# Decoder stack on eight cores: narrow attention scores in 32-row groups, four score banks filled per stream, residual part of the norms as its own step

### Which function is being tuned?

```python
def attention(q_in, kv_in, W, mask, causal):              # one site
    Q, K, V = heads(q_in @ Wq + bq), heads(kv_in @ Wk + bk), heads(kv_in @ Wv + bv)
    energy = einsum('bhsk,bhtk->bhst', Q, K)
    # layer 0 only, no biases: a length for each sequence and head
    lengths = sum(energy[:, :, 0, :] != 0, axis=-1)
    energy = where(cols >= lengths, -inf, energy)
    energy = where(cols > rows, -inf, energy) if causal else energy
    p = softmax(energy / sqrt(dk))
    return einsum('bhst,bhtk->bhsk', p, V)                # layers 1 to 3: then @ Wo + bo

layer 0, 1: x = ln1(x + self(x));  x = ln2(x + cross(x, ctx));  x = ln3(x + ffn(x))
layer 2:    x = x + self(ln1(x));  x = x + cross(ln2(x), ctx);  x = x + ffn(ln3(x))   # rotary q and k
layer 3:    x = x + self(ln1(x));  x = x + cross(ln2(x), lnc(ctx));  x = x + moe(ln3(x))
```

### What does the change do?

- Narrow scores: the 128 feature rows are used as four groups of 32 (four heads each) and no longer as two of 64. The spread keys become `k4`, four copies and not eight (two by ACT, two by POOL), with a place of its own for each stream. A unit takes eight matmuls of 32 rows and 256 columns in place of four of 64 rows and 512 columns.
- `scores` becomes a step of a stream (two units) at wide and narrow sites alike. Each of the four banks now holds four heads of both units, and one mask matmul of 512 columns covers both units in a bank (the number of mask matmuls stays). The step waits until both units of the stream before have been read, and `shift` waits until both units of its own stream have been written.
- The length mask is written by one DVE operation with two factors; before, DVE wrote `late` and POOL spread it over the heads.
- Values of sites 0 and 1 are copied by ACT and no longer by DVE. At these sites, too, the token mask is applied in the residual addition and no longer to `den`.
- The residual part of a norm (POOL) becomes a step `res` of its own, which stands later in ORDER than `norm`; the bias that three of them added in a third operation is added into a row once at the start.
- ORDER is another list: all steps have new places, and its `warm` steps hold 122 matmuls where they held 92.

```diff
--- before.py
+++ after.py
@@ -40,7 +40,9 @@
 SB = NB // NS
 SW = TOK // NS
 HP = H // 2
-K8_LOW = HP // 2
+RG = 4
+HG = H // RG
+K4_LOW = 2
 DK = D // H
 DKB = 64
 FF = 512
...
-expert_up:3.3 rstd:11.2 expert_up:5.1 gates_turn:1 expert_down:6.2 expert_down:3.3 add_bias:2 add_bias:3
-gate_bias:2 gate_bias:3 add_bias:1 gate_bias:1 expert_up:6.0 expert_down:5.1 expert_up:4.3 norm:11.2
...
+gate_bias:7 gate_bias:6 gate_bias:4 add_bias:7 add_bias:6 expert_up:7.2 add_bias:4 expert_down:7.0
+expert_down:7.2 expert_down:7.3 rstd:11.3 norm:11.3
 """
...
@@ -295,8 +297,8 @@
 def constant_layout():
 
     at, n = {}, 0
-    for name, width in (("ident", P), ("head_of_eight", HP), ("causal", T), ("iota", T), ("head_of_all", 32),
-                        ("own_head", H), ("own_rows", SB),
+    for name, width in (("ident", P), ("head_of_four", HG), ("causal", T), ("iota", T), ("head_of_all", 32),
+                        ("quad_rows", RG * 2), ("late_of", 2 * HG),
                         ("zero", 1), ("minus_half", 2),
                         ("cos", SW), ("sin", SW)):
         at[name] = (n, width)
...
 
 
-        k8 = sb("k8", [P, HP, 2 * SW])
+        keys = sb("keys", [P, 2 * HP * SW])
         c_normed = sb("c_normed", [P, NU, D])
         v8 = sb("v8", [P, 2 * SB * HP, 2 * (DK + 1)])
 
 
-        qW, kW = k8[:, :, 0:SW], k8[:, :, SW:2 * SW]
+        k4 = keys[:].rearrange("p (s j t) -> p s j t", s=NS, j=HG)
+        qW, kW = (keys[:, i * HP * SW:(i + 1) * HP * SW].rearrange("p (c t) -> p c t", t=SW) for i in range(2))
         vW = sb("vW", [P, SB, HP, DKB])
...
@@ -428,7 +426,7 @@
         rope_a = spare[:, 0:2 * SW].rearrange("p (k t) -> p k t", k=2)
         rope_b = spare[:, 2 * SW:4 * SW].rearrange("p (k t) -> p k t", k=2)
         gatesT = spare[0:NE, 4 * SW:4 * SW + TOK].rearrange("p (u t) -> p u t", u=NU)
-        len_mask = attT[:].rearrange("p c t -> p (c t)").bitcast(BF16).rearrange("p (s w) -> p s w", s=2)
+        len_mask = attT[:].rearrange("p c t -> p (c t)").bitcast(BF16).rearrange("p (s w) -> p s w", s=NS)
         mask_u8 = sb("mask_u8", [P, NU, T], U8)
 
 
...
@@ -527,11 +523,11 @@
         ident = K("ident")
 
 
-        K8_N = {x: n + 1 for n, x in enumerate([s[1:] for s in steps if s[0] == "k"])}
+        K4_N = {x: n + 1 for n, x in enumerate([s[1:] for s in steps if s[0] == "k"])}
         ROPE_N = {x: n + 1 for n, x in enumerate([s for s in steps if s[0] in ("q", "k") and SITES[s[1]]["rope"]])}
         NORM_N = {x: n + 1 for n, x in enumerate([s[1:] for s in steps if s[0] == "norm"])}
         STATS_N = {x: n + 1 for n, x in enumerate([(r, u // 2) for r, u in map(stats_of, steps) if u % 2])}
-        RES_N = {x: n + 1 for n, x in enumerate([s[1:] for s in steps if s[0] == "norm" and feeds_residual(s[1])])}
+        RES_N = {x: n + 1 for n, x in enumerate([s[1:] for s in steps if s[0] == "res"])}
         RSTD_N = {x: n + 1 for n, x in enumerate([s for s in steps if s[0] in ("rstd", "ctx_rstd")])}
         LEN_N = {x: n + 1 for n, x in enumerate([s[1:] for s in steps if s[0] == "lengths"])}
         PICK_N = {x: n + 1 for n, x in enumerate([s[1] for s in steps if s[0] == "pick"])}
...
 
-        def k8_slot(s):
-            return slice(s % 2 * SW, (s % 2 + 1) * SW)
-
-        def wait_k8_slot(engine, a, s):
-
-            wait_scores(engine, NU * a if a == WIDE_SITES[-1] + 1 and s < 2 else NU * a + 2 * s - 2)
+        def wait_k4_slot(engine, a, s):
+
+            if a == WIDE_SITES[-1] + 1:
+                wait_scores(engine, NU * a)
+            elif a > 0:
+                wait_scores(engine, NU * (a - 1) + 2 * s + 2)
+
+        def sc_half(u):
+
+            return sc[:, :, u % 2 * HG * T:(u % 2 + 1) * HG * T]
 
         def shift_operands(u):
 
-            S4 = sc[:, 2 * (u % 2):2 * (u % 2) + 2, :].rearrange("p g (j k) -> p g j k", k=T)
-            top4 = top[:, u % 2, :].rearrange("p (g j o) -> p g j o", g=2, o=1).to_broadcast([P, 2, HP, T])
-            return S4, top4, probs[:, u % 2, :].rearrange("p (g j k) -> p g j k", g=2, k=T)
+            S4 = sc_half(u).rearrange("p g (j k) -> p g j k", k=T)
+            top4 = top[:, u % 2, :].rearrange("p (g j o) -> p g j o", g=RG, o=1).to_broadcast([P, RG, HG, T])
+            return S4, top4, probs[:, u % 2, :].rearrange("p (g j k) -> p g j k", g=RG, k=T)
 
...
@@ -706,66 +706,61 @@
                                                          W(f"wv{a}", half * w, w), start=True, stop=True)
                             i.then_inc(ring.filled(step), 1)
                     elif kind == "scores":
-                        a, u = step[1:]
-                        n = NU * a + u
-                        s = u // 2
-
-                        if n >= 2:
-
-                            pe.wait_ge(scores_read, n - 1)
-                        banks = [sc[:, 2 * (u % 2) + g, :] for g in range(2)]
+                        a, s = step[1:]
+                        units = (2 * s, 2 * s + 1)
+                        if NU * a + 2 * s > 0:
+
+                            pe.wait_ge(scores_read, NU * a + 2 * s)
                         if SITES[a]["wide"]:
-                            if u == 0:
+                            if s == 0:
 
                                 pe.wait_ge(masks_done, 2)
-                            m = (pad_causal if SITES[a]["causal"] else pad)[:, u, :]
-                            for g in range(2):
-                                nc.tensor.matmul(sc[:, 2 * (u % 2) + g, :], ident_half[:], for_heads(m, HP),
-                                                 start=True, stop=False, skip_group_check=True)
+                            m = (pad_causal if SITES[a]["causal"] else pad)[:, 2 * s:2 * s + 2, :]
+                            m = m.rearrange("p u (o k) -> p u o k", o=1).to_broadcast([P, 2, HG, T])
+                            for g in range(RG):
+                                nc.tensor.matmul(sc[:, g, :], ident_half[:], m, start=True, stop=False,
+                                                 skip_group_check=True)
                             for c in range(HP):
-                                if u % 2 == 0:
-                                    ring.wait_read(pe, ("qk", a, s, "q", c))
-                                    ring.wait_read(pe, ("qk", a, s, "k", c))
-                                for half in range(2):
-                                    d = slice(half * DKB, (half + 1) * DKB)
-                                    for b in range(2):
-                                        tok = slice((2 * (u % 2) + b) * T, (2 * (u % 2) + b + 1) * T)
-                                        i = nc.tensor.matmul(
-                                            sc[b * T:(b + 1) * T, 2 * (u % 2) + half, c * T:(c + 1) * T],
-                                            qW[d, c, tok], kW[d, c, tok], start=False, stop=True,
-                                            skip_group_check=True)
+                                ring.wait_read(pe, ("qk", a, s, "q", c))
+                                ring.wait_read(pe, ("qk", a, s, "k", c))
+                                for u in units:
+                                    for half in range(2):
+                                        d = slice(half * DKB, (half + 1) * DKB)
+                                        to = sc_half(u)[:, 2 * half + c // HG, c % HG * T:(c % HG + 1) * T]
+                                        for b in range(2):
+                                            tok = slice((2 * (u % 2) + b) * T, (2 * (u % 2) + b + 1) * T)
+                                            i = nc.tensor.matmul(to[b * T:(b + 1) * T, :], qW[d, c, tok], kW[d, c, tok],
+                                                                 start=False, stop=True, skip_group_check=True)
                         else:
-                            if u % 2 == 0:
-
-                                pe.wait_ge(k8_low_done, K8_N[(a, s)])
-                                pe.wait_ge(k8_high_done, K8_N[(a, s)])
-                                if SITES[a]["rope"]:
-
-                                    pe.wait_ge(rope_done, ROPE_N[("q", a, s)])
-                                else:
-                                    ring.wait_read(pe, ("q", a, s, "q"))
+                            pe.wait_ge(k4_low_done, K4_N[(a, s)])
+                            pe.wait_ge(k4_high_done, K4_N[(a, s)])
+                            if SITES[a]["rope"]:
+
+                                pe.wait_ge(rope_done, ROPE_N[("q", a, s)])
+                            else:
+                                ring.wait_read(pe, ("q", a, s, "q"))
                             masked = SITES[a]["lengths"] or SITES[a]["causal"]
                             if SITES[a]["lengths"]:
 
                                 pe.wait_ge(len_masked, LEN_N[(a, s)])
-                                pair = own_rows[:, 2 * (u % 2):2 * (u % 2) + 2, :].rearrange("p b t -> p (b t)")
-                                for g in range(2):
```

(153 more changed lines are left out.)

212 lines of the change are left out of this document (102 added, 110 removed).

### What does the profiler show before the change?

The page is one execution under the profiler, slowest core; times in us unless marked ns, Lnnn a source line. Parts: engine busy times, 40 slices in busy tenths (PEclk is TensorE's granted clock), DMA queues, the critical chain, the costliest instruction groups (busy, mean ns, idle before and its releaser), DMA issues.

```text
span 639.0 us, 17966 instructions; the slowest of 8 cores (635.2 to 639.0 us)
## 1 busy us (share of the span) xinstructions
PE 603.1 (94%) x7252; PEld 469.8 (74%) x7252; DVE 455.7 (71%) x1031; ACT 367.3 (57%) x698; POOL 260.3 (41%) x340
## 2 busy tenths in 40 slices
PE   5998889999999999999979999988999999999998
PEld 3455566688777787977955576775776788899997
DVE  4998789888897877789648899847899763422222
ACT  4746454455344345534435658788988876644542
POOL 3468557452302202024999766566457311000000
PEclk9999698999999999999989999999999999999999
DMA  9850000000000000000007000000000000000001
GB/s 237 280 166 2 2 1 2 2 2 3 2 3 2 3 2 2 2 4 1 3 5 259 2 3 2 2 2 0 3 2 2 3 1 1 2 0 1 2 1 34
DMA packets 6257, 16.72 MB, mean 26 GB/s; under 512 B 1560, under 2 KB 4896, under 8 KB 5536
## 3 DMA queue, kind: packets, MB, share of 16 engines
q1 hardware_dynamic: 6176, 15.57, 7.9%
HBM read 15.04 MB, written 0.52 MB: 24 GB/s over the span
## 4 chain that ended last, share of the span: by engine, by line
PE 65%; POOL 12%; DVE 10%; ACT 7%; issue 5%; DMA 1%; SPq 0%; DVEq 0%; POOLq 0%; ACTq 0%
PE work L905 9%; PE work L675 8%; PE work L894 8%; PE work L787 6%; PE work L848 5%; PE work L697 4%; POOL normed L1431 4%; PE work L818 4%; PE work L684 3%; PE sc L733 3%; PE work L804 3%; PE sc L765 2%; PE work L613 2%; PE work L834 2%; ACT L1036 2%
## 5 line engine op out<-in xcount | busy, mean ns | idle before, releaser
L1387 POOL TENSOR_SCALAR rstd<-stat 128x2 f32<-128x2 f32 x52 | 11.9, 228 | 216.5 <-DVE stat L1082 216.2
L993 ACT ACTIVATE pT<-work 128x512 f32<-128x512 f32 x128 | 69.2, 594 | 47.6 <-PE work L787 47.2
L984 ACT ACTIVATE probs<-probs 128x1024 f32<-128x1024 f32 x64 | 67.2, 1054 | 39.6 <-DVE probs L1221 39.5
L1217 DVE TENSOR_REDUCE top<-sc 128x16 f32<-128x1024 f32 x64 | 77.8, 1216 | 7.5 <-PE sc L765 6.1
L1036 ACT ACTIVATE hid_late<-work,col 128x256 f32<-128x256 f32 x144 | 60.1, 475 | 39.4 <-PE work L894 39.0
L1221 DVE TENSOR_TENSOR probs<-sc,top 128x1024 f32<-128x1024 f32 x64 | 78.4, 1224 | 2.2
L1370 DVE SCALAR_TENSOR_TENSOR raw<-work,gates,raw 128x128 f32<-128x128 f32 x64 | 22.5, 351 | 70.7 <-PE work L905 70.5
L787 PE MATMUL work<-const,probs 128*128 128x128 f32 x512 | 70.3, 283 | 2.6 <-ACT hid_late L1036 1.1
L787 PEld LDWEIGHTS work<-const,probs 128*128 128x128 f32 x512 | 58.7, 145 | 16.7 <-issue 10.6
L1431 POOL TENSOR_SCALAR normed<-raw,stat,rstd 128x128 f32<-128x128 f32 x88 | 69.8, 801 | 2.9
L905 PE MATMUL work<-w_sb,hid_late 128*128 128x128 f32 x512 | 61.5, 276 | 0.6 <-ACT hid_late L1036 0.6
(11 more groups left out here) (143 smaller groups left out, 1068.7 us busy)
## 6 DMA issues: line engine op xcount, KB each, us to landing
w_sb<-weights SPq DMA_DIRECT2D x1, 4608.0 KB, 18.9
w_sb<-weights SPq DMA_DIRECT2D x2, 2048.0 KB, 12.8
row<-rows SPq DMA_DIRECT2D x1, 1344.0 KB, 9.0
w_sb<-weights SPq DMA_DIRECT2D x1, 1280.0 KB, 23.6
w_sb<-weights SPq DMA_DIRECT2D x1, 516.0 KB, 24.2
res<-x SPq DMA_DIRECT2D x4, 128.0 KB, 5.2
c_tok<-ctx SPq DMA_DIRECT2D x1, 512.0 KB, 10.6
bv_wide<-wide_bias SPq DMA_DIRECT2D x2, 256.0 KB, 20.2
```

The lines of the kernel that those rows point to most:

```text
L984: nc.scalar.activation(probs[:, u % 2, :], probs[:, u % 2, :], ACT.Exp, scale=float(dk) ** -0.5).then_inc(exp_done, 1)
L993: nc.scalar.activation(pT[:, u % 2, 4 * half:4 * half + 4, :], bank, ACT.Copy)\
L1217: link(nc.vector.tensor_reduce(top[:, u % 2, :].rearrange("p (g j) -> p g j", g=2), S4, X_AXIS, ALU.max))
```

### What were the times without the change?

| | |
|---|---|
| time, median of 3 runs | 641.53 us |
| the profiled execution's own time | 640.81 us |
| span of its slowest core | 639.0 us (cores 635.2 to 639.0) |
| mean granted TensorE clock of the cores | 0.984 to 0.997 |
| PE busy | 603.1 us (94%), 7,252 instructions |
| PE weight load busy | 469.8 us (74%) |
| DVE busy | 455.7 us (71%) |
| ACT busy | 367.3 us (57%) |
| POOL busy | 260.3 us (41%) |
| chain of waits that ended last | PE 65%, POOL 12%, DVE 10%, ACT 7%, issue 5% |

### Did it help?

Change in run time: -3.8%.

The changed kernel takes 616.25 us (median; 616.07 to 617.55) against 641.24 us of the kernel before on the same chip. The ratio is 0.9618, with a 95% interval of 0.9599 to 0.9637: 3.8% faster. The forecast was 622 us with a range of 610 to 636. Executions in which the cores of one die had a clearly lower granted clock than those of the other (one of the kernel before took 683.33 us) do not count in the ratios and shift the medians given here by 0.3 us at most, and the times of two experiments, the wide scores unit by unit and both costs given back, are given without them. The kernel before was run again beside the experiments and took 642.5 us in the first set and 641.3 us in the second (medians), so a difference between two times of this document is uncertain by about 1 us.

A forecast was written before the change was run, and what follows sets the result against it. PE was taken to bound the kernel, busy 603.1 of 639.0 us. Sum: 641.5 - 21 + 4 - 5 + 5 = 624.5, and 622 us since most of the 4 us fall in gaps; range 610 to 636.

The forecast's parts named there:

- Step 1: Narrow scores on PE: eight half-width matmuls take 0.33 us, 0.65 us a unit; over 48 units PE loses 21 us.
- Step 2: Whole kernel: PE, busy 603.1 of 639.0 us, bounds it, so its 21 us saving comes off the time in full.
- Step 3: Handoffs to PE where it idles: halved key copies, no length mask spread on POOL and a later residual part save 5 us.
- Step 4: Score banks: a stream needs all four, so 32 handoffs at 0.15 us each on average give 5 us back.
- a rival of 32 us: Score banks: lost alternation stalls PE or DVE 1 us at each of 32 handoffs, near 648 us; slower by over 2%: 0.07.
- Step 5: Wide stage: nothing is gained there, and the 5 us price of the bank handoffs falls above all there.
- Step 6: PE's `warm` steps: 30 further matmuls give back about 4 us, but mostly in gaps.

The follow-up runs named there:

- both costs given back: Changed kernel in its own order, with narrow score matmuls issued twice and key copies made twice: 652.6 and 654.2 us, two times only, no interval.

### Why the prediction held, and where its steps missed

**The main cause.** The kernel got 25 us faster because PE lost 24.3 us of busy time (603.1 to 578.8) and did not have to wait more for it: its idle time was 35.9 us before and 37.0 us after. That took two reliefs (the narrow score matmuls on PE, and the key copies on ACT and POOL) and a list of steps that was rearranged for them. With the score matmuls alone cut in the kernel before, PE's idle time rose to 57.2 us; with the key copies halved as well it was 47.9 us. In the changed kernel each part carries weight: with the narrow scores issued twice it lost 18.6 us; with the key copies made twice it lost 19.1 us; with both it lost 36 to 38 us; with the residual step put directly behind its norm it lost 10.0 us. These are prices inside a list that is fitted to the others and can't be added up to the gain: the first two alone make 37.7 us, more than 25. Neither half stands by itself: the two reliefs in the old code and list gave 1.1%, and the new code with the old list took 687.39 us, 7.2% more than before; the new list with both costs back took about 653 us, some 12 us more than before.

**Step 1: PE's narrow scores get cheaper by 21 us.** The mechanism was right and the size a little low. They fell from 52.8 to 26.9 us, 25.9 us: the estimate took 0.33 us for eight overlapping records of 256 columns, and the trace shows 26.9 / 96 = 0.28 us, half of the 0.55 us that four of 512 columns took. The allowance for issuing twice as many instructions was not needed. The Trainium skill, "TensorE: Matmul & The Clock Gate", Part 3, puts the gain of small matmuls down to tiles of the array that run at the same time. The trace agrees: one record of 32 rows is reported with 387 ns, and eight of them take 0.28 us of PE together.

**Step 2: what PE saves, the kernel saves.** This step failed as it was argued, and that the total came out near is luck. PE was busy 94% of the span, and the forecast took its saving straight from the time. In the kernel before, with only the score matmuls cut to half the columns, PE was busy 22 us less and the time fell by 0.25%, 640.64 us: PE waited 21.3 us more instead, 10.3 us for POOL's normalized rows where it had been 4.7 us, 3.0 us for ACT's probabilities where it had been 1.0, and the rest in many small pieces. The page of the kernel before has a hint of it: in the chain of waits that ended last PE has 65% and not 94%. A PE that is busy 94% can still be paced by the others: as I read it, the gaps between its jobs were short because its jobs filled the time in which ACT, POOL and DVE did theirs.

**Step 3: 5 us from the relief of ACT and POOL and from the residual step's place.** Far too small, and it is the term that made step 2 come true. Key copies made twice cost 19.1 us, although ACT is busy only 56% and POOL 38% of that kernel's span; the residual step put back behind its norm cost 10.0 us with unchanged work on every engine. Both stand in the chain norm, projection, key copies, scores, and what POOL does in between delays the scores: with the residual step back, PE waited 4.6 us in one piece for POOL's key copies, where it had been 0.4 us, and with the key copies made twice it waited 5.7 us for POOL's keys and queries, where it had been 0.8 us. A part of both prices is a lower granted clock on the slowest core (0.987 and 0.986 in place of 0.997). The spread of the length mask, which was counted in this term, was not measured by itself.

**Step 4: 5 us back for the lost alternation of the score banks, and a rival of 32 us.** Under the new list the handoff costs PE 0.2 us of waiting for DVE in the whole span, as against 0.6 before. Under the old list, with a stream's scores at the place of its first unit, PE waited 35.6 us for DVE to have read the four banks, and the kernel took 687.39 us. The rival named the right danger, and its 32 us were close to these 35.6 us; what kept it away is that the new list has the score step where both units before have been read. A stream's scores at the place of its second unit in the old list were not tried, so 687.39 us is the price of one placement and not of every old list; that run also had the residual step directly behind its norm.

**Step 5: nothing gained in the wide stage.** Right, it lost: from the first to the last wide projection the kernel took 163.7 us in place of 157.5. Of these 6.2 us, 4.0 are more busy time of PE (161.0 us in place of 157.1), with 40 records more in the stretch, which fits work that changed its place between stages, and 2.2 are more idle time. The wide stage shows 3.7 us of idle time in four pieces (one of them, 1.7 us, behind the last wide projection), each in the first run of 64 short matmuls behind the 128 score records of a stream, and each ended 1.3 to 1.5 us behind a 16 KB transfer of the instruction queue. With the wide scores made unit by unit the pieces went (0.3 us), so they come with the grouping, but the time was 618.03 us and did not fall. That edit made PE 2.5 us busier in the same stretch, with as many records and at the same clock, so what the pieces cost by themselves stays open.

**Step 6: 4 us of further warm matmuls, mostly in gaps.** The group grew from 13.6 to 18.1 us, as counted. Layer 0 has room for such work: with the scores issued twice, about 9 us more of matmuls there, the wide sites began 0.5 us later, as PE was idle 4.6 us less and its granted clock 1.00 in place of 0.98. The further `warm` matmuls had no run of their own, so what they cost, and whether they give it back through the clock, stays open. The granted clock is not the cause of the gain: over the whole kernel it was 0.984 before and 0.997 after on the two slowest cores, but one core of the kernel before had 0.997 too and took 635.2 us, while the five cores of the changed kernel with 0.997 took 610.9 to 615.8 us. So 19 us or more of the gain are there at the same clock. In 40 to 80 us the clock was 0.87 before and 0.96 after.

In sum the forecast of 622 us was near the 616 us because errors met: a saving of PE counted in full that alone was worth 1 to 2 us, a relief of the other engines counted at 5 us that was worth much more in the new list, and a price of 5 us for the banks that the new list avoided.

Left open: the old list with only the residual steps moved later was not tried, and the length mask, the value copies on ACT and the token mask in the addition were not taken apart. After the two reliefs (632.4 us in the old list), about 16 us of the gain remain, 18 by the ratio; the 10.0 us of the residual step's place in the new list may be part of them, the other 6 to 8 have no run of their own.

### What carries over to other kernels?

When an engine is busy 94% and the others feed it through short handoffs, a saving on that engine alone may be worth almost nothing: cut its work in the kernel as it stands, without the rest of the change, and see which waits grow. Costs on engines that are half idle can count almost in full where they stand between two jobs of the busy engine (25 us more of POOL with 22 us more of ACT beside it cost 19 us), so move everything that nobody waits for (here the residual part of the norm) behind what somebody does. And when a change couples buffers more tightly, judge it only with the order of steps remade: the same code was 3.8% faster with a new list and 7.2% slower with one way of putting it into the old one.

### What did the runs show of the hardware?

Matmuls of 32 rows and 64 columns of weights shared PE eight at a time without loss in fp32: half the columns for each took half the time (0.28 us for eight of 256 columns in place of 0.55 us for four of 512). The times from start to start agree. In the kernel before the scores of two units lie between 452.42 and 454.57 us, 2.15 us, and in the changed kernel between 426.44 and 427.50 us, 1.06 us:

```profile
452.42 2.22 PE L765 MATMUL sc<-k,qT 64*64 64x512 f32 x16
454.57 0.44 PE L613 MATMUL work<-const,c_normed 128*128 128x128 f32 x2
```

```profile
426.44 1.12 PE L760 MATMUL sc<-keys,qT 32*64 32x256 f32 x32
427.50 1.09 PE L782 MATMUL work<-const,probs 128*128 128x128 f32 x8
```

ACT's key copies got cheaper for each one as well: 589 ns as Identity with a bias from a tile, 501 ns as Copy with only a scale from a tile, for the same 128 x 256 elements. In the Trainium skill, "ScalarE: Activation LUTs", section "What ACT_TABLE_LOAD costs", each operand that is a pointer to one value a partition adds about 93 ns; the 88 ns here agree.

The busy time of a group of matmuls overstates short runs. The 64 mask matmuls of the narrow sites took 19.5 us before and 16.4 us after, with the same count and shape, and those of the wide sites 9.6 and 8.2 us at the full clock; only the run is longer, four in place of two. From start to start a run of two took 0.52 us (247.36 to 247.88) and one of four 0.96 us (265.39 to 266.35), so the real difference is 0.26 against 0.24 us for each: a record's end lies over the start of the next kind of work and is counted once for each run.

Behind the 128 score records of a stream of the wide sites PE paused in the next run of short matmuls for 0.2 to 1.7 us, with nothing waited for, and went on 1.2 to 1.6 us after a 16 KB block of the instruction queue had ended (15 pieces on five cores). With runs of 64 score records and other work between them 0.3 us of such pauses were left.
